# A decoder layer on eight cores: the reciprocal roots of the norms made by VectorE alone

**Trace summary.** One profiled execution on the slowest core, in us unless ns is written; L12 is line 12 of the kernel. 1 busy time (PEld: TensorE's weight loads), 2 busy tenths in 40 slices (PEclk: granted clock), 3 DMA queues, 4 the chain that ended last, 5 costly groups with the idle time before them and its releaser, 6 DMA issues. The chain is left out here.

```text
span 402.9 us, 9963 instructions; the slowest of 8 cores (400.3 to 402.9 us)
## 1 busy us (share of the span) xinstructions
PE 368.3 (91%) x3040; PEld 316.5 (79%) x3040; DVE 345.5 (86%) x1438; ACT 266.8 (66%) x872; POOL 210.8 (52%) x343
## 2 busy tenths in 40 slices
PE   1968899999999999999998898759998999999897
PEld 0957788788887989887896668537988897899796
DVE  4699998998999988989999775677998899898593
ACT  2663699846878577696699788554665765685141
POOL 0298468764677546479677880734063316206013
PEclk9979999999999999999999999967999999999999
DMA  7950300020002000000200102010001000000000
GB/s 184 311 153 0 81 1 2 3 78 2 2 2 80 2 2 2 2 2 2 40 30 2 28 0 105 26 39 12 3 26 29 26 22 18 27 2 2 27 2 26
DMA packets 10543, 14.11 MB, mean 35 GB/s; under 512 B 5020, under 2 KB 7932, under 8 KB 10364
## 3 DMA queue, kind: packets, MB, share of 16 engines
q1 hardware_dynamic: 10492, 13.49, 12.0%
HBM read 11.70 MB, written 1.05 MB: 32 GB/s over the span
## 5 line engine op out<-in xcount | busy, mean ns | idle before, releaser
L459 POOL TENSOR_TENSOR s_sm<-s_sm,s_rinv 128x512 f32<-128x512 f32 x64 | 67.6, 1079 | 28.4 <-DVE s_rinv L925 28.3
L622 ACT ACTIVATE s_sm<-s_sm,s_nm 128x256 f32<-128x256 f32 x128 | 63.8, 505 | 6.2 <-DVE s_nm L916 6.1
L916 DVE CUSTOM_DVE_ANT_0 s_sm<-s_ps,s_mb 128x256 f32<-128x256 f32 x128 | 48.1, 419 | 6.9 <-PE s_ps L957 3.2
L1535 ACT ACTIVATE w_raw<-w_raw,nmx 128x120 f32<-128x120 f32 x112 | 42.9, 386 | 8.7 <-DVE nmx L1764 7.7
L1908 PE MATMUL x_ps<-x_x2th,wh 128*128 128x256 f32 (+1 forms) x136 | 40.7, 300 | 1.6 <-DVE x_x2tl L1643 1.5
L636 ACT ACTIVATE s_pt<-s_ps 128x512 f32<-128x512 f32 x64 | 36.8, 594 | 5.9 <-PE s_ps L1136 5.6
L1136 PE MATMUL s_ps<-idn,s_sm 128*128 128x128 f32 x256 | 38.0, 278 | 1.1 <-ACT s_pt L636 1.1
L1477 POOL TENSOR_TENSOR x_hrl<-x_hf,x_hrh 128x256 fp32r<-128x256 f32 x32 | 22.9, 735 | 30.7 <-ACT x_hrh L1591 30.1
L1908 PE MATMUL x_ps<-x_x2tl,wh 128*128 128x256 f32 (+1 forms) x136 | 38.5, 283 | 0.0
L1908 PE MATMUL x_ps<-x_x2th,wl 128*128 128x256 f32 (+1 forms) x136 | 38.5, 283 | 0.0
L957 PE MATMUL s_ps<-s_pt,s_va 128*64 128x256 f32 x256 | 34.0, 390 | 1.3 <-DVE s_nm L916 0.7
(11 more groups left out here) (237 smaller groups left out, 1270.5 us busy)
## 6 DMA issues: line engine op xcount, KB each, us to landing
w_raw<-in_w SPq DMA_DIRECT2D x8, 385.0 KB, 5.0
s_sm<-in_w SPq DMA_DIRECT2D x2, 512.0 KB, 7.5
s_pt<-in_w SPq DMA_DIRECT2D x2, 512.0 KB, 7.7
w_raw<-in_w SPq DMA_DIRECT2D x1, 1024.0 KB, 6.5
s_pt<-in_w SPq DMA_DIRECT2D x2, 384.0 KB, 7.4
s_g1t<-in_w SPq DMA_DIRECT2D x2, 384.0 KB, 9.5
x<-in_x SPq DMA_DIRECT2D x1, 768.0 KB, 11.0
kbd<-front_r SPq DMA_DIRECT2D x48, 15.0 KB, 1.8
```

The lines of the kernel that those rows point to most:

```text
L459: nc.gpsimd.tensor_tensor(two, two, rinv[:, u % DEEP, 2 * j:2 * j + 2].unsqueeze(2) .broadcast_to([P, 2, L]), ALU.mult).then_inc(pr_ready[ ...
L622: ins = nc.scalar.activation(sm[:, u % DEEP, h, :], sm[:, u % DEEP, h, :], ACT.Exp, bias=nm[:, u % DEEP, h:h + 1], scale=-1.0, accum_out=r ...
L916: ins = nc.vector.tensor_tensor_reduce(out=sm[:, u % DEEP, h, :], in0=fb.bank(s)[:, i * L:(i + 1) * L], in1=mb[:, t, :], scale=-SCALE, sca ...
L1535: ins = nc.scalar.activation(lm[:, t, h, :], lm[:, t, h, :], ACT.Exp, bias=nmx[:, t, h:h + 1], scale=-1.0, accum_out=sm[:, t, h:h + 1])
```

**Old kernel.**

| | before |
|---|---|
| median of the timed runs | 404.93 us (lowest 404.4) |
| the profiled execution: its time / its span | 404.69 us / 402.9 us |
| spans of the 8 cores | 400.3 to 402.9 us |
| TensorE busy (share of the span) | 368.3 us (91%) |
| VectorE | 345.5 us (86%), 1438 instructions |
| ScalarE | 266.8 us (66%) |
| GpSimd | 210.8 us (52%), 343 instructions |
| granted TensorE clock, mean over the cores | 0.974 to 0.983 |

**Task.**

```python
def _layernorm(x, axis=-1, eps=1e-05):
    m = jnp.mean(x, axis=axis, keepdims=True)
    v = jnp.var(x, axis=axis, keepdims=True)
    return (x - m) / jnp.sqrt(v + eps)
...
x = x + _L0_attn_ref(_layernorm(x, axis=-1), ...)
x = x + _L0_xattn_ref(_layernorm(x, axis=-1), ctx_1024, ctx_1024, ...)
x = x + _L0_ffn_ref(_layernorm(x, axis=-1), ...)
```

**Change tried.** The seven roots of GpSimd are made by VectorE, with the nine linked steps that row 0 had. In the order lists each of these units moves to the place right before the normalisation that reads it.

```diff
-    a_m0.0.2 a_s1.0.1 w_split.0.7 a_th.0.1.0 b_pj.0.1.0 a_r0.0.2 a_s1.0.2 a_norm.1 a_m0.0.3 a_s1.0.3 a_ns.1.0
...
+    a_r1.0.4 b_og.0.1 b_kx.0.0 w_split.0.9 a_m1.0.5 b_pj.0.1.1 a_m0.0.7 a_r0.0.7 a_r1.0.5 a_norm.1 a_xn.1 b_og.0.2
...   (a_norm.2, a_norm.3, x_norm.3, y_norm.3, c_norm.2 and c_norm.3 likewise, each to right before its _xn unit)
     GpSimd, first half (and the same in the second, as c_norm):
-                elif kind in ("a_norm", "x_norm", "y_norm") and (k or kind != "a_norm"):
-                    pool.wait_ge(guess, NG * (k + 1 + AFTER[kind[0]]))
-                    for n in range(3):
-                        link(nc.gpsimd.tensor_tensor(nt[:, :], rstd[:, :], rstd[:, :], ALU.mult))
-                        link(nc.gpsimd.tensor_tensor(nt[:, :], nt[:, :], var[:, :], ALU.mult))
-                        link(nc.gpsimd.tensor_scalar(nt[:, :], nt[:, :], -0.5, 1.5, ALU.mult, ALU.add))
-                        i = nc.gpsimd.tensor_tensor(rstd[:, :], rstd[:, :], nt[:, :], ALU.mult)
-                        if n < 2:
-                            link(i)
-                        else:
-                            i.then_inc(rstd_ready, 1)
     VectorE, first half (and the same in the second, as c_norm):
-                if kind == "a_norm":
-                    if k == 0:
-                        dve.wait_ge(guess, NG)
...
+                if kind in ("a_norm", "x_norm", "y_norm"):
+                    dve.wait_ge(guess, NG * (k + 1 + AFTER[kind[0]]))
+                    for n in range(3):
+                        link(nc.vector.tensor_tensor(nt[:, :], rstd[:, :], rstd[:, :], ALU.mult))
+                        link(nc.vector.scalar_tensor_tensor(nt[:, :], nt[:, :], -0.5, var[:, :], ALU.mult, ALU.mult))
+                        i = nc.vector.scalar_tensor_tensor(rstd[:, :], nt[:, :], 1.5, rstd[:, :], ALU.add, ALU.mult)
+                        if n < 2:
+                            link(i)
+                        else:
+                            i.then_inc(rstd_ready, 1)
```

More of the change, by code:

```diff
@@ L149 @@
     a_s0.0.3 a_m0.0.0 a_si.0.0 a_th.0.0.1 w_split.0.5 b_pj.0.0.1 a_r0.0.0 w_split.0.6 a_m0.0.1 a_r0.0.1 a_s1.0.0
-    a_m0.0.2 a_s1.0.1 w_split.0.7 a_th.0.1.0 b_pj.0.1.0 a_r0.0.2 a_s1.0.2 a_norm.1 a_m0.0.3 a_s1.0.3 a_ns.1.0
-    a_m1.0.0 a_th.0.1.1 a_r0.0.3 a_r1.0.0 a_ns.1.1 a_m1.0.1 a_ns.1.2 a_m0.0.4 a_r1.0.1 a_ns.1.3 a_m1.0.2 a_ns.1.4
-    a_r0.0.4 w_split.0.8 a_r1.0.2 a_m0.0.5 a_si.0.1 b_qx.0.0 a_m1.0.3 a_r0.0.5 b_og.0.0 a_r1.0.3 a_m0.0.6 a_r0.0.6
-    a_m1.0.4 a_r1.0.4 b_og.0.1 b_kx.0.0 w_split.0.9 a_m1.0.5 b_pj.0.1.1 a_m0.0.7 a_r0.0.7 a_r1.0.5 a_xn.1 b_og.0.2
+    a_m0.0.2 a_s1.0.1 w_split.0.7 a_th.0.1.0 b_pj.0.1.0 a_r0.0.2 a_s1.0.2 a_m0.0.3 a_s1.0.3 a_ns.1.0 a_m1.0.0
+    a_th.0.1.1 a_r0.0.3 a_r1.0.0 a_ns.1.1 a_m1.0.1 a_ns.1.2 a_m0.0.4 a_r1.0.1 a_ns.1.3 a_m1.0.2 a_ns.1.4 a_r0.0.4
+    w_split.0.8 a_r1.0.2 a_m0.0.5 a_si.0.1 b_qx.0.0 a_m1.0.3 a_r0.0.5 b_og.0.0 a_r1.0.3 a_m0.0.6 a_r0.0.6 a_m1.0.4
+    a_r1.0.4 b_og.0.1 b_kx.0.0 w_split.0.9 a_m1.0.5 b_pj.0.1.1 a_m0.0.7 a_r0.0.7 a_r1.0.5 a_norm.1 a_xn.1 b_og.0.2
     b_pj.0.2.0 b_s.0.0 a_m1.0.6 b_og.0.3 b_mk.0.0 a_r1.0.6 b_m.0.0.0 a_xt.1 b_m.0.0.1 a_m1.0.7 b_qx.0.1 b_e.0.0
@@ L159 @@
     b_pj.1.0.0 b_t.0.2.1 b_o.0.1 a_s0.1.3 b_h.0.0 b_g.0.1 b_e.0.4 b_m.0.5.0 b_s.0.5 a_m0.1.0 b_qx.0.3 b_n.0.4
[L160 to L172, removed]
+    b_m.0.5.1 a_r0.1.0 b_h.0.1 a_ns.2.4 a_th.1.1.0 b_kx.0.3 b_g.0.2 b_t.0.3.0 a_si.1.1 a_th.1.1.1 b_o.0.2 b_pj.1.0.1
@@ new lines @@
+    a_s1.1.0 b_e.0.5 a_s1.1.1 b_og.1.0 b_s.0.6 b_t.0.3.1 a_m0.1.1 b_t.0.4.0 b_m.0.6.0 b_n.0.5 b_s.0.7 b_t.0.4.1
+    b_o.0.3 a_s1.1.2 a_r0.1.1 b_m.0.6.1 a_m0.1.2 b_h.0.2 a_s1.1.3 b_e.0.6 b_m.0.7.0 a_m1.1.0 a_r0.1.2 b_m.0.7.1
+    b_o.0.4 b_g.0.3 b_n.0.6 a_r1.1.0 a_m0.1.3 b_g.0.4 a_m1.1.1 b_t.0.5.0 a_r0.1.3 b_h.0.3 b_og.1.1 a_r1.1.1 a_m0.1.4
+    a_m1.1.2 a_r0.1.4 a_norm.2 a_xn.2 b_t.0.5.1 b_pj.1.1.0 b_e.0.7 b_h.0.4 a_m0.1.5 b_o.0.5 b_t.0.6.0 b_g.0.5
+    a_r0.1.5 a_m0.1.6 b_n.0.7 b_kx.1.0 b_qx.1.0 a_r1.1.2 b_pj.1.1.1 a_m1.1.3 a_xt.2 a_r0.1.6 a_r1.1.3 b_g.0.6
@@ new lines @@
+    a_m0.1.7 b_h.0.5 a_m1.1.4 b_t.0.6.1 b_pj.1.2.0 a_r1.1.4 b_o.0.6 a_m1.1.5 a_r1.1.5 a_r0.1.7 b_og.1.2 a_iq.2
+    b_mk.1.0 a_ik.2 b_t.0.7.0 a_vg.2.0 b_s.1.0 a_wt.2 b_m.1.0.0 b_m.1.0.1 b_t.0.7.1 b_pj.1.2.1 a_si.2.0 a_m1.1.6
+    b_qx.1.1 b_kx.1.1 b_g.0.7 b_h.0.6 a_th.2.0.0 a_vg.2.1 b_h.0.7 a_r1.1.6 a_m1.1.7 b_o.0.7 a_r1.1.7 b_mk.1.1
+    a_ns.3.0 b_w1a.0 a_ns.3.1 b_n.1.0 b_pj.1.3.0 b_e.1.0 b_s.1.1 b_w1b.0 b_m.1.1.0 b_m.1.1.1 b_pj.1.3.1 a_th.2.0.1
+    b_qx.1.2 b_e.1.1 b_m.1.2.0 b_m.1.2.1 b_t.1.0.0 b_s.1.2 a_ns.3.2 a_s0.2.0 b_og.1.3 a_s0.2.1 a_ns.3.3 b_n.1.1
@@ L173 @@
+    a_ns.3.4 b_e.1.2 a_s0.2.2 b_m.1.3.0 b_n.1.2 a_s0.2.3 b_s.1.3 b_m.1.3.1 b_qx.1.3 b_kx.1.2 b_t.1.0.1 b_e.1.3
+    b_w0.0 b_o.1.0 a_th.2.1.0 a_m0.2.0 b_g.1.0 a_r0.2.0 b_n.1.3 a_si.2.1 b_h.1.0 a_m0.2.1 a_s1.2.0 b_t.1.1.0
     b_t.1.1.1 a_s1.2.1 a_r0.2.1 b_t.1.2.0 b_s.1.4 b_t.1.2.1 b_m.1.4.0 b_m.1.4.1 b_m.1.5.0 a_th.2.1.1 x_ns.3.0
-    a_s1.2.2 a_norm.3 b_s.1.5 b_kx.1.3 b_g.1.1 a_s1.2.3 b_n.1.4 a_m1.2.0 b_m.1.5.1 b_o.1.1 b_pj.2.0.0 a_r1.2.0
-    a_m1.2.1 a_m0.2.2 b_e.1.4 b_m.1.6.0 b_t.1.3.0 a_xn.3 b_og.2.0 b_e.1.5 b_s.1.6 b_t.1.3.1 b_h.1.1 b_e.1.6
+    a_s1.2.2 b_s.1.5 b_kx.1.3 b_g.1.1 a_s1.2.3 b_n.1.4 a_m1.2.0 b_m.1.5.1 b_o.1.1 b_pj.2.0.0 a_r1.2.0 a_m1.2.1
@@ L176 @@
+    a_m0.2.2 b_e.1.4 b_m.1.6.0 b_t.1.3.0 a_norm.3 a_xn.3 b_og.2.0 b_e.1.5 b_s.1.6 b_t.1.3.1 b_h.1.1 b_e.1.6
     b_m.1.6.1 b_pj.2.0.1 b_t.1.4.0 b_g.1.2 a_r0.2.2 a_r1.2.1 b_h.1.2 a_m0.2.3 a_m1.2.2 b_o.1.2 b_n.1.5 b_t.1.4.1
@@ L192 @@
     b_pj.3.1.1 b_g.2.4 b_n.2.7 b_o.2.4 a_m1.3.3 a_r0.3.7 b_t.2.6.0 a_r1.3.3 b_g.2.5 b_qx.3.0 a_m1.3.4 b_h.2.4
-    b_t.2.6.1 b_mk.3.0 a_r1.3.4 x_norm.3 a_m1.3.5 b_o.2.5 b_kx.3.0 b_h.2.5 y_ns.3.0 a_r1.3.5 b_pj.3.2.0 b_pj.3.2.1
-    b_og.3.1 a_m1.3.6 a_r1.3.6 b_t.2.7.0 b_kx.3.1 b_t.2.7.1 b_m.3.0.0 b_h.2.6 b_g.2.6 a_m1.3.7 b_o.2.6 x_xn.3
+    b_t.2.6.1 b_mk.3.0 a_r1.3.4 a_m1.3.5 b_o.2.5 b_kx.3.0 b_h.2.5 y_ns.3.0 a_r1.3.5 b_pj.3.2.0 b_pj.3.2.1 b_og.3.1
+    a_m1.3.6 a_r1.3.6 b_t.2.7.0 b_kx.3.1 b_t.2.7.1 b_m.3.0.0 b_h.2.6 b_g.2.6 a_m1.3.7 b_o.2.6 x_norm.3 x_xn.3
     b_s.3.0 b_m.3.0.1 b_e.3.0 b_o.2.7 b_g.2.7 a_r1.3.7 b_s.3.1 b_mk.3.1 b_m.3.1.0 y_ns.3.1 b_og.3.2 b_n.3.0 b_qx.3.1
@@ L199 @@
     y_ns.3.3 w_next.3.3 b_n.3.4 b_h.3.0 y_ns.3.4 b_o.3.0 b_e.3.4 b_s.3.4 b_m.3.5.0 b_g.3.1 b_m.3.5.1 b_s.3.5
[L200 to L206, removed]
+    b_t.3.2.0 b_qx.3.3 x_ng.3 b_t.3.2.1 b_n.3.5 b_o.3.1 x_kv.3 b_e.3.5 b_t.3.3.0 b_m.3.6.0 x_q.3.0 b_t.3.3.1 b_h.3.1
+    b_m.3.6.1 x_kb.3.0 b_e.3.6 b_s.3.6 x_q.3.1 b_t.3.4.0 b_h.3.2 b_m.3.7.0 b_t.3.4.1 b_o.3.2 b_o.3.3 b_s.3.7 b_n.3.6
+    x_l.3.0.0 x_kb.3.1 b_e.3.7 b_t.3.5.0 b_g.3.2 b_m.3.7.1 b_t.3.5.1 x_e.3.0.0 x_s.3.0.0.0 x_s.3.0.0.1 b_o.3.4
+    x_l.3.0.1 b_t.3.6.0 b_g.3.3 x_s.3.0.1.0 b_n.3.7 b_t.3.6.1 x_s.3.0.1.1 b_o.3.5 b_h.3.3 b_h.3.4 b_g.3.4
+    x_s.3.1.0.0 x_s.3.1.0.1 x_l.3.1.0 b_g.3.5 x_e.3.0.1 b_o.3.6 y_norm.3 y_xn.3 b_t.3.7.0 x_s.3.1.1.0 b_t.3.7.1
+    y_ct.3 b_h.3.5 x_l.3.1.1 b_g.3.6 b_g.3.7 b_h.3.6 b_h.3.7 x_s.3.1.1.1 b_o.3.7 y_xt.3 x_e.3.1.0 b_w1a.3 w_next.3.4
+    y_q.3.0 y_q.3.1 x_e.3.1.1 b_w1b.3 b_w0.3
 """)
@@ L1188 @@
     c_n2.0.0 c_n2.0.1 c_n2.0.2 w_down.0.1 w_down.0.2 c_n2.0.3 c_xb.1 c_ns.2.3 c_e.1.0.0 f_cp.0 c_n2.0.4 c_v.1
-    c_norm.2 c_s.1.0.1 c_n2.0.5 c_n2.0.6 c_n2.0.7 c_n2.0.8 c_re.1.0 c_e.1.0.1 c_n2.0.9 c_l.1.0.0 c_n2.0.10 c_s.1.1.0
+    c_s.1.0.1 c_n2.0.5 c_n2.0.6 c_n2.0.7 c_n2.0.8 c_re.1.0 c_e.1.0.1 c_n2.0.9 c_l.1.0.0 c_n2.0.10 c_s.1.1.0
     c_l.1.0.1 c_n2.0.11 c_n2.0.12 c_n2.0.13 c_ct.2 c_s.1.1.1 c_x2.0 c_ns.2.4 c_p.1.0.0 c_p.1.0.1 c_e.1.1.0 c_e.1.1.1
-    w_down.0.3 c_p.1.1.0 c_x3.0 c_s.1.2.0 c_l.1.1.0 c_xn.2 c_r.1.0 c_p.1.1.1 c_s.1.2.1 f_gt.0 c_s.1.3.0 c_l.1.1.1
@@ L1192 @@
[L1192 to L1200, removed]
+    w_down.0.3 c_p.1.1.0 c_x3.0 c_s.1.2.0 c_l.1.1.0 c_norm.2 c_xn.2 c_r.1.0 c_p.1.1.1 c_s.1.2.1 f_gt.0 c_s.1.3.0
@@ new lines @@
+    c_l.1.1.1 f_gu.0.0 f_g2.0 f_rt.0.0 f_rt.0.1 f_rt.0.2 f_rt.0.3 f_rt.0.4 c_s.1.3.1 c_e.1.2.0 f_gv.0.0 f_gu.0.1
+    c_rb.1.0 c_o.1.0 c_e.1.2.1 c_p.1.2.0 f_rt.0.5 f_rt.0.6 f_gv.0.1 c_e.1.3.0 f_rt.0.7 f_rt.0.8 f_rt.0.9 f_rt.0.10
+    f_gu.0.2 f_rt.0.11 c_ol.1.0 f_rt.0.12 f_gu.0.3 f_gv.0.2 f_rt.0.13 c_p.1.2.1 c_e.1.3.1 f_rt.0.14 c_r.1.1 c_xt.2
+    f_gu.0.4 f_rt.0.15 f_rt.0.16 f_gv.0.3 f_rt.0.17 c_re.1.1 f_rt.0.18 f_hh.0.0 f_rt.0.19 c_kv.2 f_h.0.0 c_ns.3.0
+    f_gv.0.4 c_p.1.3.0 c_p.1.3.1 c_ct.3 f_cb.0.0 c_kb.2.0 f_gu.0.5 f_cb.0.1 f_h.0.1 c_q.2.0 c_oh.1.0 f_h.0.2
@@ L1201 @@
+    f_gv.0.5 c_rb.1.1 c_ng.2 f_h.0.3 f_gu.0.6 f_hh.0.1 c_ol.1.1 c_ns.3.1 c_oh.1.1 c_ns.3.2 f_hh.0.2 c_ns.3.3 f_h.0.4
+    f_h.0.5 c_o.1.1 f_gv.0.6 f_cb.0.2 f_gu.0.7 f_h.0.6 f_hh.0.3 f_gv.0.7 f_cb.0.3 f_h.0.7 f_hh.0.4 f_hh.0.5 c_w.1
+    f_hh.0.6 c_n2.1.0 f_hh.0.7 c_n2.1.1 c_s.2.0.0 c_s.2.0.1 c_s.2.1.0 c_n2.1.2 c_xb.2 c_q.2.1 c_n2.1.3 c_l.2.0.0
+    c_s.2.1.1 c_n2.1.4 c_n2.1.5 c_l.2.0.1 c_n2.1.6 c_n2.1.7 c_n2.1.8 c_n2.1.9 c_n2.1.10 c_n2.1.11 c_e.2.0.0 c_kb.2.1
```

(14 more changed lines are left out.)

**Estimate beforehand.** VectorE and TensorE were taken to bind the self-attention half together; 1.8 + 1.8 + 2.0 = 5.6 us of VectorE's 12.3, less about 1.6 us from GpSimd, gave net +4 us: 404.9 + 4 = 409 us, range 403.5 to 415.

**Outcome.** Run time went up by 3.5%.

The changed kernel takes 419.06 us (median) against 404.93 us: the ratio is 1.0351 with a 95% interval of 1.0338 to 1.0365. It is slower by 3.5%, outside the forecast range, and slower by more than VectorE's whole additional time.

A forecast was written before the change was run, and what follows sets the result against it.

The forecast's parts named there:

- A root costs VectorE 1.76 us, 12.3 us for seven.: Seven roots put into VectorE's line ahead of their normalisations: 1.76 us each, mostly linked steps nothing overlaps, 12.3 us more.
- Half of it is taken in by slack: After the first root: 0.9 us counted for each near 78 and 122 us, 0.5 us for each of four later.
- The first root counts in full, 1.8 us.: Near 38 us TensorE already waits 1.0 and 1.2 us for VectorE's work, so this root adds all its 1.8 us.
- GpSimd's earlier weight splits return 1.6 us.: GpSimd, freed of the roots, makes weight splits and rotations earlier, which may return about 1.6 us.
- The strongest other side was 403 us: Freeing GpSimd's weight splits and key rotation from the first root's 1.70 us wait and 3.2 us returns more than VectorE loses.
- That the roots stand right ahead of the normalisation was a rival: Rival to the theory in the experiments: the root's place, on the way to TensorE's turn, is the cost; no chance given.

**Why the prediction was wrong.**

The forecast was 409 us: 404.9, plus 5.6 us of VectorE's 12.3, less 1.6 us that GpSimd would give back. The measured sum is 404.9 + 10.9 + 3.3 = 419.1 us. The main cause is VectorE's own time: with the seven roots on neither engine the kernel takes 408.16 us, and with them on VectorE 419.06.

- *A root costs VectorE 1.76 us, 12.3 us for seven.* This held for the steps: 1.75 us in the trace after the change, where none is held. Nine linked steps follow each other every 0.195 us, with durations of 0.16. The Trainium skill, "Perfetto Trace Analysis", section "Optimizing Scalar/DVE Operations", says that a profiled VectorE instruction lasts about twice its engine time, since the second half overlaps with the next one. The trace before the change agrees that there is overlap where nothing is linked: a reciprocal of 128x4 at 47.26 us took 0.17 us, and the next instruction began 0.11 us behind its start. A linked step has no such overlap; no run here unlinked them.
- *Half of it is taken in by slack: 0.9 us of each root of rows 2 and 3 reach the end, and 0.5 us of each of the four later ones.* This step failed most. I took the idle time of VectorE in stretches of 40 us for slack at the root. On the slowest core the delay of TensorE grows at each root and stays: 1.2 us at row 2, 1.8 at row 3, 1.7 at the next and 3.4 at the fifth. The slack that a root can use is what lies at its place, about 0.5 us: at row 2, with three linked steps in place of nine (0.57 us), the root cost 0.05 us, with nine 1.23. At row 3 and at the fourth root, where one step is held, the root lasts 2.27 and 2.20 us from its first step to its last, in place of 1.72, and costs 1.83 and 1.71. In all, three steps cost 2.1 us and nine 10.9, so cutting the steps to a third cuts the price to a fifth.
- *TensorE's clock* was no term of the sum. Where the granted clock fell behind the wait for a root (to 0.66 to 0.74 over the next 5 or 6 us, in place of 1.00), the root cost 3.3 to 3.4 us. On cores where it did not fall, the same root cost 1.8 (row 3) or 1.9 to 2.0 (the fifth root, `y_`, second of the cross-attention).
- *The first root counts in full, 1.8 us.* For the root itself this was right: on cores 0 and 2, which have one held step of the guess with the roots on VectorE and with the roots on neither engine, TensorE loses 3.3 us at this place in the one and 1.6 in the other. But on the slowest core it lost 5.3 us. There GpSimd held two steps of the guess, the first estimate that the root starts from, for 2.0 us each. TensorE then waited 3.7 us for the queries. Behind that wait it was 4.1 us later than before the change, and at the lower clock that followed (0.57 from 36 to 48 us) 7.1 us; 6.7 of it stayed, with 1.4 from the start. With this one root back on GpSimd neither step is held, the clock stays at 1.00, and the kernel took 415.82 us, 3.2 us less.
- *GpSimd's earlier weight splits return 1.6 us.* The sign was wrong, and the 1.6 was worked out from no row. With the roots gone from both engines the kernel is 3.3 us slower than before. The root, and the wait for its guess, had kept GpSimd's splits of 2.4 us out of the stretch where VectorE works on the guess; now they run there, and VectorE's steps of 0.16 us take 2.15 and 2.17, ending with the split. The Trainium skill, "SBUF — State Buffer", section "Who interferes with whom", says that GpSimd and VectorE share a port pair, that a VectorE instruction in a two-port mode, or one with two SBUF inputs against a GpSimd instruction that reads SBUF, needs it, and that whoever comes first keeps it for the whole instruction. The traces agree: in every case shown here GpSimd's instruction had started first, and the held step ended within 0.04 us of its end. With the roots on neither engine, the three cores with both steps held and one with a longer stretch at the lower clock took 405.5 to 405.7 us, and the other four 401.4 to 402.1, no more than before. How much of the 3.3 us is the holding and how much the lower clock behind it was not isolated: keeping GpSimd busy with idle copies of its steps made the guess short again, but the splits then held the root itself (steps of 0.84 and 0.78 us), and only 0.7 us came back.
- *The strongest other side was 403 us, GpSimd's held-up splits returning more than VectorE loses.* The splits do come earlier (33.83 us for the second, where the pair ran from 34.45 to 39.19 before); but before the change TensorE's matmuls waited for nothing of GpSimd between 30 and 75 us, so there was next to nothing to return.
- That the roots stand right ahead of the normalisation was a rival, and it is open in part. Moved up to right behind the guess the roots make 420.96 us, so moving them saves nothing. But there GpSimd holds more of their steps: row 2's root takes 3.0 us and costs 1.8, row 3's takes 3.35 and costs 1.6. An early root without the holding might cost less than a late one; no run shows it.

Open stays why the clock falls on some cores and not on others behind the same wait (1.8 us at row 3, 2.3 us at the fifth root).

**What to carry to other kernels.**

Where two engines are both full and feed each other, price what is added to either one in full, less the idle time right at its place (here some 0.5 us), and not by the idle share of a wide stretch. A wait that TensorE gets in this way can cost more than itself, so read the granted clock behind it, core by core (here a fall added some 1.4 us). Before work is taken off an engine with time to spare, look at what moves up in its order and what runs beside that: a GpSimd instruction of 2.4 us that now starts beside VectorE's small SBUF instructions can hold one of them up to its own end. Here the chain of tiny linked steps was better left on the engine that is not binding, though it is slower there (3.2 us on GpSimd against 1.75).

**What the runs showed of the hardware.**

GpSimd's weight splits of 2.4 us held one-input VectorE steps of 128x2 for 2 us. The holding is not confined to long splits and one-input instructions. At the fifth root (`y_`), after the change, two steps with both inputs in SBUF are held in turn by two ordinary GpSimd instructions; the timeline of VectorE, then GpSimd:

```profile
249.11 0.16 DVE L669 TENSOR_TENSOR s_nt<-rstd 128x2 f32<-128x2 f32 x1
249.31 0.69 DVE L670 SCALAR_TENSOR_TENSOR s_nt<-s_nt,s_var 128x2 f32<-128x2 f32 x1
250.03 0.65 DVE L671 SCALAR_TENSOR_TENSOR rstd<-s_nt,rstd 128x2 f32<-128x2 f32 x1
...
249.28 0.70 POOL L404 TENSOR_TENSOR front_r<-front_f,front_r 128x240 fp32r<-128x240 f32 x1 [1.28 <-ACT front_r L521]
249.94 0.72 POOL L453 TENSOR_TENSOR s_otl<-s_on,s_oth 128x256 fp32r<-128x256 f32 x1
```

0.69 and 0.65 us in place of 0.16 are 1.0 us of the step at this root.

Nor is every VectorE instruction that stays in SBUF held. Beside a pair of splits, after the change, a search for the eight largest values took 0.42 us, as it does elsewhere; VectorE, then GpSimd:

```profile
25.40 0.42 DVE L837 MAX8 s_top<-front_f 128x8 f32<-128x256 f32 x1
...
24.75 4.70 POOL L383 TENSOR_TENSOR wl<-s_sm,wh 128x1024 fp32r<-128x1024 f32 x2
```

Which steps are hit differs between cores with the same program: with the roots on neither engine, three of the eight had both guess steps held and five had one. What decides it no run shows.

The same wait of TensorE may or may not be followed by a lower clock. At the fifth root it waited 2.3 us for VectorE on core 6 and on core 0; the stretch behind it, core 6 and then core 0 (busy us and instructions of PE, PEld, DVE, ACT, POOL; granted clock, DMA, GB/s):

```profile
251.00:256.00 5.00, 3.60 (x19) 3.62 (x20) 3.42 (x21) 3.22 (x12) 1.42 (x2) 0.66 0.01 2
251.00:256.00 5.00, 5.00 (x44) 5.00 (x44) 2.90 (x11) 4.94 (x16) 1.45 (x2) 1.00 0.01 3
```

On core 6 this root made TensorE 3.4 us later, on core 0 it made it 2.0 us later.
